# Octonion gate and up with one shared product for outputs r and r + 4, and gated rows split by token tile

## The edit

With the octonion signs, output r is C·c + D·d, where c and d are halves of x (256 features each) and C and D halves of the weights; output r + 4 has the halves of the weights exchanged, up to signs. Both are now made from three products of half the depth: a shared one, C times a sum of c and d (with signs), and one more for each output, with differences of the weight halves and with d or c alone. VectorE makes the differences in place in GU (table_sums, 14 operations) and the four sums of x of each tile (x_sums); their high and low parts are EH and EL. This holds for the first 128 of the 176 rows of each output, in 8 pairs of outputs (4 pairs, 2 halves of the tokens), each with 6 products of 4 matmuls. The last 48 rows of each output are copied to GR and made as before, in 3 tiles a half (direct). ScalarE copies a shared product out of its bank and VectorE adds the other two to it. Gated rows stay in float32 (F) and are split a token tile at a time, 11 x 128 columns in one operation, high part on ScalarE and low part on GpSimd. The last product has as many matmuls as before, with the rows of DN in the new order, and a bank for each token tile.

```diff
-        FH = sb("FH", [P, OM, TOK], F32R)
-        FL = sb("FL", [P, OM, TOK], F32R)
-        GU = sb("GU", [P, 2, KT, OCT * OHP], F32R)
+        F = sb("F", [P, OM, TOK])
+        EH = sb("EH", [P, 4, TOK], F32R)
+        EL = sb("EL", [P, 4, TOK], F32R)
+        rest = ExitStack()
+        GR = sb("GR", [P, 2, KT, 3 * P], F32R, rest)
+        rest.close()
+        gm = sb("gm", [P, 2, SEQ])
+        um = sb("um", [P, 2, SEQ])
+        ut = sb("ut", [P, 2, SEQ])
+        tables = ExitStack()
+        GU = sb("GU", [P, 2, KT, OCT * OHP], F32R, tables)
+        tables.close()
+        HS = sb("HS", [P, 8, OM, P], F32R)
...
+        REST = (OHP - P) // 3
+        ROWS = OCT // 2
+        PARTS = 6
...
+        def first_rows(k):
+            return slice(OHP * k, OHP * k + P)
...
+        def sums_of_x(i):
+
+            return F[:, 7:11, tile(i)]
+
+        def d_rows(i):
+
+            return F[:, 6, 2 * P * (i % CPB):2 * P * (i % CPB + 1)]
+
+        def part_bank(q):
+            return ps[q % 8]
+
+        def crossed(r, t):
+
+            return r % 2 == 1 and t == 1
+
+        SHARED, UPPER, LOWER = 0, 1, 2
+
+        def part_operands(r, kind, t):
+
+            c, d = (t + 2, t) if crossed(r, t) else (t, t + 2)
+            if kind == SHARED:
+                return c, r, None
+            return (d, r, d) if kind == UPPER else (c, r + ROWS, c)
...
-            for n in range(2 * OM):
-                hf, m = divmod(n, OM)
-                pool.wait_ge(f_hi, n + 1)
-                pool.tensor_tensor(FL[:, m, half(hf)], gbuf[:, n % 2, :], f(FH[:, m, half(hf)]), ALU.subtract
-                                   ).then_inc(f_lo, 1)
             for i in range(TILES):
+                pool.wait_ge(e_hi, i + 1)
+                pool.tensor_tensor(EL[:, :, tile(i)], sums_of_x(i), f(EH[:, :, tile(i)]), ALU.subtract
+                                   ).then_inc(e_lo, 1)
+
+            def hidden_lo(i):
+                pool.wait_ge(f_hi, i + 1)
+                if i in LO_SPARE:
+                    high = spare(*HI_SPARE[i]) if i in HI_SPARE else (
+                        HS[:, i - 2, 0:9, :].rearrange("p (t b) q -> p t b q", b=3), HS[:, i - 2, 9:11, :])
+                    for out_ap, rows, hi in zip(spare(*LO_SPARE[i]), f_rows(i), high):
+                        ins = pool.tensor_tensor(out_ap, rows, f(hi), ALU.subtract)
+                else:
+                    ins = pool.tensor_tensor(HS[:, i + 4], F[:, :, tile(i)], f(HS[:, i - 2]), ALU.subtract)
+                ins.then_inc(f_lo, 1)
+
+            for i in range(CPB):
+                hidden_lo(i)
+            for i in range(CPB):
+                rln_of(i, var_ready[1], rln_ready[1])
+                hidden_lo(CPB + i)
+            for i in range(CPB, TILES):
...
+            act.wait_ge(gu_in, 16 * OCT * OCT)
+            act.wait_ge(h_lo, NJ + 2)
+            for g in range(2):
+                for j in range(3):
+                    rows = GU[:, g].rearrange("p t (k o) -> p t k o", o=OHP)[:, :, :, P + REST * j:P + REST * (j + 1)]
+                    act.activation(GR[:, g, :, tile(j)].rearrange("p t (k o) -> p t k o", k=OCT), f(rows), ACT.Copy
+                                   ).then_inc(rest_laid, 1)
...
+            def e_hi_of(i):
+                act.wait_ge(e_made, i + 1)
+                act.activation(EH[:, :, tile(i)], sums_of_x(i), ACT.Copy).then_inc(e_hi, 1)
+
+            def split_rows(i):
+                act.wait_ge(tr3, i + 1)
+                act.activation(d_rows(i), ps[i % CPB][:, 2 * P:4 * P], ACT.Copy).then_inc(d_copied, 1)
+                hi_of(act, i, tr3, hi3, ps[i % CPB])
+
...
+            for i in range(CPB):
+                split_rows(i)
+            direct_gate(0)
+            e_hi_of(0)
+            e_hi_of(1)
+            direct_gate(1)
+            split_rows(4)
+            split_rows(5)
+            e_hi_of(2)
+            direct_gate(2)
+            split_rows(6)
+            split_rows(7)
+            e_hi_of(3)
+            e_hi_of(4)
+            direct_gate(3)
+            for i in range(5, TILES):
+                e_hi_of(i)
+            direct_gate(4)
+            direct_gate(5)
+
+            def copy_shared(p, buf, part, count):
+                act.wait_ge(part_ps, PARTS * p + part + 1)
+                act.activation(buf[:, p % 2, :], part_bank(PARTS * p + part)[:, :], ACT.Copy).then_inc(m1_copied, 1)
+
+            def pair_silu(p, e):
+                hf, r = divmod(p, ROWS)
+                act.wait_ge(m_sum, 4 * p + e + 1)
+                gate = F[:, 3 + 2 * r + e, half(hf)]
+                act.activation(gate, gate, ACT.Silu, scale=oscale[:, 0:1]).then_inc(m_silu, 1)
+
+            def hidden_hi(i):
+                if i in HI_SPARE:
+                    for out_ap, rows in zip(spare(*HI_SPARE[i]), f_rows(i)):
+                        ins = act.activation(out_ap, rows, ACT.Copy)
+                else:
+                    ins = act.activation(HS[:, i - 2], F[:, :, tile(i)], ACT.Copy)
+                ins.then_inc(f_hi, 1)
+
+            for p in range(2 * ROWS):
+                if p >= 2:
+                    act.wait_ge(m_sum, 4 * (p - 2) + 2)
+                copy_shared(p, gm, 0, 1)
+                pair_silu(p, 0)
+                if p >= 2:
+                    act.wait_ge(f_made, 2 * (p - 1))
+                copy_shared(p, um, 3, 2)
+                pair_silu(p, 1)
+                if p in (ROWS + 1, ROWS + 2):
+
+                    act.wait_ge(f_made, 2 * ROWS)
+                    act.wait_ge(funit, 3)
+                    hidden_hi(p - ROWS - 1)
+            act.wait_ge(part_ps, PARTS * 2 * ROWS)
+            act.wait_ge(funit, 6)
+            hidden_hi(2)
+            hidden_hi(3)
+            act.wait_ge(f_made, 4 * ROWS)
+            for i in range(CPB, TILES):
+                hidden_hi(i)
...
-            def ffn(n, g, q=None):
-                hf, m = divmod(n, OM)
+            def direct(n, g, q=None):
+
+                hf, j = divmod(n, 3)
                 lo, hi = (0, SEQ) if q is None else (q * 2 * P, (q + 1) * 2 * P)
                 tokens = slice(hf * SEQ + lo, hf * SEQ + hi)
+                bank = ps[4 + 2 * (n % 2) + g][:, lo:hi]
                 for t in range(KT):
-                    w = GU[:, g, t, tile(m)]
-                    bank = ps[2 * (n % 2) + g][:, lo:hi]
+                    w = GR[:, g, t, tile(j)]
                     pe.matmul(bank, w, AH[:, t, tokens], start=t == 0, stop=False)
                     mm = pe.matmul(bank, w, AL[:, t, tokens], start=False, stop=t == KT - 1)
                 return mm
 
-            pe.wait_ge(gu_in, 16 * OCT * OCT)
-
-            for q in range(2):
-                pe.wait_ge(lo3, 2 * (q + 1))
-                gate, up = ffn(0, 0, q), ffn(0, 1, q)
-            gate.then_inc(fgate_ps, 1)
-            up.then_inc(fup_ps, 1)
-            for n in range(1, 2 * OM):
-                if n == OM:
-                    pe.wait_ge(lo3, TILES)
-                if n >= 2:
-                    pe.wait_ge(funit, n - 1)
-                ffn(n, 0).then_inc(fgate_ps, 1)
-                ffn(n, 1).then_inc(fup_ps, 1)
-                if n <= CPB:
-                    turn3(CPB + n - 1)
-
-            pe.wait_ge(dn_in, 16 * OCT * len(hidden_rows()))
+            def direct_halves(n):
+                for q in range(2):
+                    pe.wait_ge(lo3, CPB * (n // 3) + 2 * (q + 1))
+                    gate, up = direct(n, 0, q), direct(n, 1, q)
+                gate.then_inc(fgate_ps, 1)
+                up.then_inc(fup_ps, 1)
+
+            pe.wait_ge(rest_laid, 6)
+            pe.wait_ge(ln, residual_in(5))
+            direct_halves(0)
+            pe.wait_ge(ln, residual_in(6))
+            direct(1, 0).then_inc(fgate_ps, 1)
+            pe.wait_ge(ln, residual_in(7))
+            direct(1, 1).then_inc(fup_ps, 1)
+            turn3(4)
+            turn3(5)
+            pe.wait_ge(fgate_act, 1)
+            direct(2, 0).then_inc(fgate_ps, 1)
+            pe.wait_ge(funit, 1)
+            direct(2, 1).then_inc(fup_ps, 1)
+            turn3(6)
+            turn3(7)
+            pe.wait_ge(funit, 2)
+            direct_halves(3)
+            for n in (4, 5):
+                pe.wait_ge(fgate_act, n - 1)
+                direct(n, 0).then_inc(fgate_ps, 1)
+                pe.wait_ge(funit, n - 1)
+                direct(n, 1).then_inc(fup_ps, 1)
+
+            def wait_read(q):
+
+                p, part = divmod(q, PARTS)
+                if part % 3 == SHARED:
+                    pe.wait_ge(m1_copied, 2 * p + part // 3 + 1)
+                else:
+                    pe.wait_ge(m_sum, 4 * p + part - part // 3)
+
+            def pair_part(p, part):
+
+                hf, r = divmod(p, ROWS)
+                g, kind = divmod(part, 3)
+                q = PARTS * p + part
+                if q >= 8:
+                    wait_read(q - 8)
+                for t in range(2):
+                    tw, k, tx = part_operands(r, kind, t)
```

(202 more changed lines are left out.)

## The program it belongs to

```python
def oct_ternary_linear(xp, W):
    Wq = ternary_dequant(W)                    # scale * {-1, 0, 1}
    M = jnp.einsum('jik,jod->koid', S_OCT, Wq) # S_OCT: signs, one j for each i and k
    return jnp.einsum('...id,koid->...ko', xp, M)

xp = x.reshape(B, T, 8, 64)
gate = oct_ternary_linear(xp, w_gate).reshape(B, T, -1)   # 8 outputs of 170
up = oct_ternary_linear(xp, w_up).reshape(B, T, -1)
h = jax.nn.silu(gate) * up
out = oct_ternary_linear(h.reshape(B, T, 8, 170), w_down).reshape(B, T, 512)
x = _layernorm(x + out, axis=-1)
```

## The kernel as it stood

| what | before |
|---|---|
| time, median of 3 runs | 489.35 us (488.67 to 490.41) |
| the profiled execution: its time, its span | 490.03 us, 488.3 us |
| TensorE busy | 473.3 us, 97% |
| VectorE busy | 274.4 us, 56% |
| ScalarE busy | 172.7 us, 35% |
| GpSimd busy | 239.6 us, 49% |
| gate and up of the octonion layer | first matmul at 360.7 us, last at 442.6 us |
| last product of the octonion layer | from there to about 484 us |

### Profiler output for the unedited kernel

The page is one execution under the profiler, slowest core; times in us unless marked ns, Lnnn a source line. Parts: engine busy times, 40 slices in busy tenths (PEclk is TensorE's granted clock), DMA queues, the critical chain, the costliest instruction groups (busy, mean ns, idle before and its releaser), DMA issues.

```text
span 488.3 us, 6118 instructions
## 1 busy us (share of the span) xinstructions
PE 473.3 (97%) x2191; PEld 383.4 (79%) x2191; DVE 274.4 (56%) x421; ACT 172.7 (35%) x275; POOL 239.6 (49%) x228
## 2 busy tenths in 40 slices
PE   6999989999999999999999999999999999999995
PEld 5978866675678888888888888888888888888885
DVE  4687997689975963535445652234784212113444
ACT  6568656243222443352343422332024332331000
POOL 5424889678751558778888421232223334333010
PEclk9998999999999999999999999999999999999999
DMA  8310144001100111211121156772111110000111
GB/s 307 129 67 21 44 143 134 31 1 43 45 0 1 44 44 43 86 44 44 50 79 43 43 151 174 169 181 59 43 32 34 39 41 10 2 0 0 66 43 66
DMA packets 32618, 31.68 MB, mean 65 GB/s; under 512 B 15568, under 2 KB 26064, under 8 KB 32592
## 3 DMA queue, kind: packets, MB, share of 16 engines
q1 hardware_dynamic: 32592, 31.34, 21.3%
HBM read 27.06 MB, written 4.26 MB: 64 GB/s over the span
## 4 chain that ended last, share of the span: by engine, by line
PE 82%; DVE 6%; issue 5%; POOL 4%; ACT 2%; DMA 1%; POOLq 0%; DVEq 0%; ACTq 0%
PE ps L911 12%; PE ps L912 11%; PE ps L913 11%; PE ps L1241 8%; PE ps L1240 8%; PE ps L1131 7%; PE ps L1130 7%; PE ps L1132 6%; PE ps L1275 4%; PE ps L1274 4%; DVE xn L1288 2%; POOL RH L473 1%; PE ps L919 1%; DVE yg L1442 1%; POOL rstd L454 1%
## 5 line engine op out<-in xcount | busy, mean ns | idle before, releaser
L1240 PE MATMUL ps<-AH,GU 128*128 128x512 f32 (+1 forms) x184 | 69.7, 383 | 0.0
L1241 PE MATMUL ps<-AL,GU 128*128 128x512 f32 (+1 forms) x184 | 69.5, 381 | 0.0
L911 PE MATMUL ps<-AH,WH 128*128 128x512 f32 (+1 forms) x160 | 61.1, 382 | 0.9 <-DVE AL L335 0.9
L912 PE MATMUL ps<-AL,WH 128*128 128x512 f32 (+1 forms) x160 | 59.7, 373 | 0.0
L913 PE MATMUL ps<-AH,WL 128*128 128x512 f32 (+1 forms) x160 | 59.5, 372 | 0.0
L609 POOL TENSOR_TENSOR FL<-gbuf,FH 128x512 fp32r<-128x512 f32 x22 | 28.4, 1293 | 50.3 <-ACT FH L892 50.3
L1636 DVE SCALAR_TENSOR_TENSOR gbuf<-ps,oscale,gbuf 128x512 f32<-128x512 f32 x22 | 16.5, 750 | 56.0 <-PE ps L1241 56.0
L911 PE MATMUL ps<-WH,AH 128*128 128x512 f32 x112 | 43.8, 391 | 0.0
L913 PE MATMUL ps<-WH,AL 128*128 128x512 f32 x112 | 43.7, 390 | 0.0
L912 PE MATMUL ps<-WL,AH 128*128 128x512 f32 x112 | 43.6, 389 | 0.0
L1585 DVE TENSOR_TENSOR AL<-hraw,AH 128x1024 fp32r<-128x1024 f32 x12 | 21.5, 1832 | 37.2 <-ACT AH L866 37.2
(11 more groups left out here) (206 smaller groups left out, 1082.5 us busy)
## 6 DMA issues: line engine op xcount, KB each, us to landing
wraw<-w_stream SPq DMA_DIRECT2D x25, 512.0 KB, 3.3
GU<-gu_table SPq DMA_DIRECT2D x64, 88.0 KB, 2.8
out<-xr SPq DMA_DIRECT2D x7, 256.0 KB, 2.0
xr<-x_rows SPq DMA_DIRECT2D x3, 512.0 KB, 6.1
oraw<-oct_raw SPq DMA_DIRECT2D x1, 1056.0 KB, 9.3
wraw<-w_out SPq DMA_DIRECT2D x2, 512.0 KB, 3.3
DN<-dn_table SPq DMA_DIRECT2D x32, 32.0 KB, 1.9
gu_table<-tpos SPq DMA_DIRECT2D x2, 352.0 KB, 3.2
```

The costliest lines, as they stand in the source:

```text
L911: pe.matmul(out_ap, sH, mH, start=start, stop=False)
L912: pe.matmul(out_ap, sH, mL, start=False, stop=False)
L1240: pe.matmul(bank, w, AH[:, t, tokens], start=t == 0, stop=False)
L1241: mm = pe.matmul(bank, w, AL[:, t, tokens], start=False, stop=t == KT - 1)
```

## Measured

Change in run time: -2.8%.

The changed kernel takes 476.09 us, median of 4 runs (475.29 to 476.89), against 489.88 us of the kernel before (488.67 to 490.73). The ratio is 0.972, 95% interval 0.9692 to 0.9749: 13.8 us faster. The forecast was 477.4 us.

What follows compares the result with a forecast made beforehand. The prediction took the kernel to be bound by TensorE, busy 97% of the span: 489.35 - 14.5 (64 matmuls removed at 0.226 us) + 2.5 (waits and weight sums) = 477.4 us, range 474.3 to 481.0.

Steps and rivals of the forecast that it cites:

- the rival that was named: VectorE in the pairs, sharing memory with GpSimd, takes over 7.4 us a pair, ending about 493 us; slower 0.03.
- the margin that the forecast counted: In the pairs, VectorE's 4.3 us hides under TensorE's 5.4 us a pair, with eight banks to run ahead.

## Looking back

### Why the prediction was right

**The main cause.** Sharing one product between outputs r and r + 4 takes 64 matmuls of 512 columns out of a stream on TensorE that has no gaps; that is what the kernel gains, 13.8 us. With the sharing alone undone and the rest of the change kept, the kernel took 490.01 us, even with the kernel before (ratio 1.0015, 0.9988 to 1.0042). With the changed kernel's shared products simply done twice, which brings 64 matmuls back and leaves all other work in place, it took 490.23 us, 14.1 us more than the changed kernel (15.1 us by the ratios to the kernel before of each session; 14.8 us in the traces).

**The price of a matmul was the spacing, not the duration.** The forecast took 226 ns for a matmul from the length of the stream, where the page gives a mean duration of 383 ns, because matmuls overlap. By durations the saving would have been 64 x 383 ns = 24.5 us; it was forecast as 14.5 and gate and up became 82.1 - 68.8 = 13.3 us shorter. Another 0.7 us of the two profiled executions' difference lies ahead of the change and is from run to run.

**The missing 1.2 us.** Of it 0.8 us come from where the weights lie: the forecast priced the remaining matmuls at the spacing of the old ones, but those of outputs 1 to 3 and 5 to 7 came at 229 to 233 ns. With all weights read from the places of outputs 0 and 4 the eight pairs (four pairs of outputs, two halves of the tokens) took 43.5 us in place of 44.3. The other 0.4 us lie in the direct rows, the last 48 rows of each output, which are made as before while sums and copies for the pairs go on beside them: they took 24.5 us, also in three variants that keep that side work, and 24.1 us in two kernels without it. The trace marks one wait there, 0.3 us of TensorE's weight loads for VectorE.

**The term that was too large.** The forecast added 2.5 us: 2 us of waits where the down product hands over to the octonion layer, and 0.5 us for weight sums that would delay the last split of hidden rows. The waits were 0.4 us, as above. The weight sums took 5.8 us, began as the table landed, and left VectorE 0.92 us of idle time before the split, so nothing slipped. So 2.1 us were too much, and the weights' place cost 0.8 us that the forecast didn't have; the difference is the 1.3 us between the forecast (477.4) and the result (476.09), which is that close because the two errors partly cancel. Set against its own start, the forecast was of 12.0 us (from 489.35) where 13.8 us were gained (from 489.88). A kernel with as many matmuls and no side work at all took 475.35 us against 476.09.

**VectorE: hidden as forecast in five pairs, and by its place in the program in the last three.** The forecast had 4.3 us of VectorE a pair against 5.4 us of TensorE. The operations have the forecast durations, four at 0.69 and two at 0.75 us, until GpSimd begins to split gated rows. Then a product of VectorE with both operands in SBUF takes 2.83, 3.13 and 3.60 us in place of 0.75, three times, and VectorE is done with the pairs 7.7 us after TensorE. This is the mechanism of the rival that was named, VectorE slowed by a busier GpSimd. The rival gave VectorE 7.4 us a pair, a figure that no row was shown for; from pair 6 on it was 6.8 and 7.1 us, so its size was nearly right, but GpSimd begins to split only at 418.6 us, when VectorE is at the last operation of pair 6 of 8, and TensorE had no wait in the two pairs left. It struck again in the last product, where four normalisations took 2.88 to 2.90 us in place of 0.55. That it did not set the pace is owed to where the splits fall and not to the margin that the forecast counted; the forecast did not follow VectorE past the pairs. This is argued from the timelines; no run moved the splits.

The Trainium skill, page "SBUF — State Buffer", section "SBUF: two separate sides", says that a VectorE operation with two SBUF inputs and a GpSimd operation that reads SBUF share a pair of ports by an exclusive lock, and that one blocks until the other's instruction is over. The trace agrees: the product begun at 418.99 us, under a split that runs from 418.60 us, took 2.83 us, to 0.55 us past the end of the split's first part at 421.27 us, and the split's second part, begun meanwhile, took 1.19 us in place of the 0.74 us of the kernel without side work; while sums with one operand in PSUM kept 0.68 us beside the splits, and in a kernel whose products read PSUM all sixteen kept 0.75 us, two of them wholly under such splits.

**How much room was left.** With three of the four sums of each pair done twice, 24 more sums of 0.69 us or 16.6 us of VectorE, the kernel took 481.61 us: 5.5 us of them showed. Eight banks, more than one pair of work, absorb the lag at first, and the last three tiles of the last product, where VectorE takes 3.0 us a tile to TensorE's 5.0, pay back part; in the tiles ahead of them VectorE, under GpSimd's splits, takes 5.3 us and loses ground. With the added sums the pairs took 1.5 us more, by waits for banks in the last pair, the last product 1.6 us more, by a wait for GpSimd's split of the third tile, and the end behind the last matmul 2.3 us more. In the changed kernel VectorE is level with TensorE again only at the last half tile, where it waits 0.21 us. So the side work is free by a narrow margin, and a little more work of VectorE in the pairs would be paid at the end of the program and not where it is put. That is argued from the timelines and the one run with more sums; smaller additions were not run.

### What to carry to other kernels

Where TensorE's stream has no gaps, price a removed matmul by the spacing of starts, and undo only that part of the change to see that it is all of the gain. Then follow the engine that got the side work past the stage in which it got it: its lag can be carried in the banks and paid back in a later stage or grow there, and the end of the program is where to look which it was. A high share of busy time on that engine doesn't tell which of its operations will stretch when GpSimd works beside it; operations with an operand in PSUM did not.

### What was not expected of the hardware

The spacing of 512-column matmuls, at the clock of 2.4 GHz, depended on where their weights lie. Outputs lie 704 bytes apart in the table. The weights of outputs 0 and 4, at multiples of 256 bytes from its start, came at 226.7 ns, like those of the kernel before, which were cut at multiples of 512 bytes. Those of outputs 1 and 5 (192 bytes past a multiple of 256) came at about 229 ns, those of 2 and 6 (128 past) and of 3 and 7 (64 past) at about 233 ns, and taking all from the first two places brought all pairs to 226.7 ns. The duration of a weight load stayed at 187 to 192 ns. Only these offsets were seen, so whether the remainder by 256 bytes is the rule stays open.

GpSimd's splits made single products of VectorE up to 4.8 times as long (3.60 us against 0.75), and four normalisations of 128 x 512, 0.55 us otherwise, took 2.88 to 2.90 us in the same kernel though they read only one operand of 512 columns. GpSimd paid too: a split of 128 x 256 took 1.19 us in place of 0.74 where a stretched product of VectorE ran beside it.
